# A four-layer graph network on one core: the summing pass of layer 1 with three slots and GpSimd

### What does this kernel compute?

```python
def _L1_gnn_ref(x, edge_index, edge_attr, W1, b1, ln_g, ln_b, W2, b2, eps):
    row, col = (edge_index[0], edge_index[1])          # src, dst
    message = jax.nn.relu(x[col] + edge_attr)
    message_reduce = jax.ops.segment_sum(message, row, num_segments=x.shape[0])
    h = (1.0 + eps) * x + jax.nn.relu(message_reduce)
    ...
```

### What does the change do?

The slots are three (`DEEP`) in place of two; the waits and the number of units in one turn of the loop follow from that. The three one-hot slots lie in `msg_all`. `lo` goes from VectorE to GpSimd. `mid` runs one unit behind on ScalarE. The numbers 0 to 127 are copied once into a PSUM bank, and `mark` reads them there.

```diff
--- before.py
+++ after.py
@@ -64,7 +64,8 @@
 WHOLE = 1.5 * 2.0 ** 23
 CUT = 7
 UNITS = TILES * TILES // CUT
-PER = 2 * CUT
+DEEP = 3
+PER = 2 * DEEP * CUT
 LAST = N_EDGES // GE
 LAST_P = (N_EDGES - LAST * GE) // SUB
 assert TILES % CUT == 0 and (N_EDGES - LAST * GE) % SUB == 0 and GROUPS - LAST <= SLOTS
@@ -241,9 +242,9 @@
     cell_buf = [parts_all[:, b * TILES * ROW:(b + 1) * TILES * ROW] for b in range(2)]
     msum = acc[:, NPAD - TILES * D:]
     HOTW, SPW = CUT * P // 2, CUT * 3 * D // 2
-    hot_n = [scratch[:, b * HOTW:(b + 1) * HOTW].bitcast(BF16) for b in range(2)]
-    three = [scratch[:, 2 * HOTW + b * SPW:2 * HOTW + (b + 1) * SPW].bitcast(BF16) for b in range(2)]
-    rem = [scratch[:, 2 * HOTW + 2 * SPW + b * CUT * D:2 * HOTW + 2 * SPW + (b + 1) * CUT * D] for b in range(2)]
+    hot_n = [msg_all[:, s * HOTW:(s + 1) * HOTW].bitcast(BF16) for s in range(DEEP)]
+    three = [scratch[:, s * SPW:(s + 1) * SPW].bitcast(BF16) for s in range(DEEP)]
+    rem = [scratch[:, DEEP * SPW + s * CUT * D:DEEP * SPW + (s + 1) * CUT * D] for s in range(DEEP)]
 
     w_pq = [sb(f"w_pq{l}", [D + 1, 2 * HID]) for l in (0, 2, 3)]
     w_pq = {0: w_pq[0], 2: w_pq[1], 3: w_pq[2]}
@@ -1621,13 +1622,16 @@
     def sum_pass():
 
         cell_in = [Tally(sem(f"m_cell_in{b}")) for b in range(2)]
-        hot_ready, hi_ready, rem_ready, mid_ready, three_ready, seg_done, out_done = (
+        hot_ready, hi_ready, rem_ready, mid_ready, three_ready, seg_done, out_done, iota_out = (
             Tally(sem(f"m_{n}")) for n in ("hot_ready", "hi_ready", "rem_ready", "mid_ready", "three_ready",
-                                           "seg_done", "out_done"))
+                                           "seg_done", "out_done", "iota_out"))
 
         def unit(k, i):
 
-            return i * PER + k, i * 2 + k // CUT, k % CUT, k // CUT % 2, k % 2
+            return i * PER + k, i * 2 * DEEP + k // CUT, k % CUT, k // CUT % 2, k % DEEP
+
+        def cells_in(eng, k, i):
+            cell_in[k // CUT % 2].wait(eng, 16 * (i * DEEP + k // CUT // 2 + 1))
 
         def m_of(b, u):
             return cell_buf[b][:, u * CUT * ROW:(u + 1) * CUT * ROW].rearrange("p (t w) -> p t w", w=ROW)[:, :, 0:D]
@@ -1656,24 +1660,19 @@
             def _(dve):
                 def mark(k, i):
                     n, c, u, b, s = unit(k, i)
-                    cell_in[b].wait(dve, 16 * (i + 1))
-                    seg_done.wait(dve, n - 1)
+                    cells_in(dve, k, i)
+                    seg_done.wait(dve, n - DEEP + 1)
                     of = cell_buf[b].bitcast(BF16)[:, u * CUT * 2 * ROW:(u + 1) * CUT * 2 * ROW]\
                         .rearrange("p (t w) -> p t w", w=2 * ROW)[:, :, 2 * D:2 * D + 1]
                     nc.vector.tensor_tensor(hot_n[s].rearrange("p (t n) -> p t n", n=P), of.to_broadcast((P, CUT, P)),
-                                            iota_n[:, None, :].to_broadcast((P, CUT, P)), ALU.is_equal)\
+                                            bank[6][:, None, 0:P].to_broadcast((P, CUT, P)), ALU.is_equal)\
                         .then_inc(hot_ready.sem, 1)
 
                 def left(k, i):
                     n, c, u, b, s = unit(k, i)
                     hi_ready.wait(dve, n + 1)
-                    three_ready.wait(dve, n - 1)
+                    three_ready.wait(dve, n - DEEP + 1)
                     nc.vector.tensor_tensor(rem3(s), m_of(b, u), part(s, 0), ALU.subtract).then_inc(rem_ready.sem, 1)
-
-                def lo(k, i):
-                    n, c, u, b, s = unit(k, i)
-                    mid_ready.wait(dve, n + 1)
-                    nc.vector.tensor_tensor(part(s, 2), rem3(s), part(s, 1), ALU.subtract).then_inc(three_ready.sem, 1)
 
                 def result(k, i):
                     n, c, u, b, s = unit(k, i)
@@ -1683,15 +1682,17 @@
                                                 bank[b][:, 0:3 * D].rearrange("p (k d) -> p d k", k=3), AX.X, ALU.add)\
                             .then_inc(out_done.sem, 1)
 
-                over(dve, [(0, mark), (0, left), (1, lo), (3, result)], PER, UNITS, 1)
+                nc.vector.tensor_copy(bank[6][:, 0:P], iota_n[:, :]).then_inc(iota_out.sem, 1)
+                iota_out.wait(dve, 1)
+                over(dve, [(0, mark), (0, left), (3, result)], PER, UNITS, 1)
                 out_done.wait(dve, TILES)
 
             @block.scalar
             def _(act):
                 def hi(k, i):
                     n, c, u, b, s = unit(k, i)
-                    cell_in[b].wait(act, 16 * (i + 1))
-                    seg_done.wait(act, n - 1)
+                    cells_in(act, k, i)
+                    seg_done.wait(act, n - DEEP + 1)
                     nc.scalar.activation(part(s, 0), m_of(b, u), ACT.Copy).then_inc(hi_ready.sem, 1)
 
                 def mid(k, i):
@@ -1699,11 +1700,16 @@
                     rem_ready.wait(act, n + 1)
                     nc.scalar.activation(part(s, 1), rem3(s), ACT.Copy).then_inc(mid_ready.sem, 1)
 
-                over(act, [(0, hi), (0, mid)], PER, UNITS, 1)
+                over(act, [(0, hi), (1, mid)], PER, UNITS, 1)
 
             @block.gpsimd
             def _(pool):
-                hold(pool)
+                def lo(k, i):
+                    n, c, u, b, s = unit(k, i)
+                    mid_ready.wait(pool, n + 1)
+                    nc.gpsimd.tensor_tensor(part(s, 2), rem3(s), part(s, 1), ALU.subtract).then_inc(three_ready.sem, 1)
+
+                over(pool, [(0, lo)], PER, UNITS, 1)
 
             @block.tensor
             def _(pe):
```

### What did one profiled run look like?

One profiled execution on the slowest core, in us unless ns is written; L12 is line 12 of the kernel. 1 busy time (PEld: TensorE's weight loads), 2 busy tenths in 40 slices (PEclk: granted clock), 3 DMA queues, 4 the chain that ended last, 5 costly groups with the idle time before them and its releaser, 6 DMA issues. The chain is left out here.

```text
span 9925.5 us, 163910 instructions
## 1 busy us (share of the span) xinstructions
PE 6311.6 (64%) x33017; PEld 5418.7 (55%) x33017; DVE 4947.0 (50%) x12841; ACT 2322.8 (23%) x5687; POOL 5991.6 (60%) x6299
## 2 busy tenths in 40 slices
PE   5888888875555555433333655555557777777773
PEld 4777777764444444322222555555555566666661
DVE  4333333345555555555555322222222677777775
ACT  1111111114333333333333200000001233333330
POOL 3777777747777777600000377777774677777770
PEclk9999999985555555555555555555555555555555
DMA  3444444432222222211111111111111223222220
GB/s 101 125 122 122 124 122 124 123 80 68 67 67 67 67 67 67 65 66 63 62 66 53 30 41 41 41 41 41 41 41 37 82 83 83 82 83 83 82 83 10
DMA packets 725154, 722.53 MB, mean 73 GB/s; under 512 B 396209, under 2 KB 542662, under 8 KB 718798
## 3 DMA queue, kind: packets, MB, share of 16 engines
q1 hardware_dynamic: 473648, 329.43, 11.9%
q0 software_dynamic: 200608, 310.11, 11.5%
q10 hardware_dynamic: 50830, 82.24, 2.7%
HBM read 569.81 MB, written 151.97 MB: 73 GB/s over the span
## 5 line engine op out<-in xcount | busy, mean ns | idle before, releaser
L1077 POOL DMA_INDIRECT work<-p_tab,idx x4704 | 4459.4, 948 | 1749.2 <-issue 1429.1
L1113 PE MATMUL bank<-rows,stack_all 64*128 64x128 f32 (+1 forms) x9408 | 2391.5, 432 | 1545.3 <-DVE stack_all L1247 1542.5
L1113 PEld LDWEIGHTS bank<-rows,stack_all 64*128 64x128 f32 (+1 forms) x9408 | 2090.0, 324 | 1763.8 <-DVE stack_all L1247 1041.9
L1266 DVE TENSOR_TENSOR work<-work,bank 128x512 f32<-128x512 f32 (+1 forms) x1176 | 703.7, 598 | 2550.2 <-DMA work<-p_tab,idx 2549.9
L1511 POOL DMA_INDIRECT cells<-msg_all,idx_e x1564 | 1497.3, 957 | 550.7 <-issue 474.8
L1127 PE MATMUL bank<-onehot,msg_all 128*128 128x32 f32 (+2 forms) x9408 | 1592.3, 333 | 20.3 <-DVE onehot L1330 8.9
L1127 PEld LDWEIGHTS bank<-onehot,msg_all 128*128 128x128 f32 (+2 forms) x9408 | 1434.6, 258 | 241.7 <-issue 186.1
L1526 PE MATMUL bank<-rows,stack_all 32*128 32x64 f32 x3136 | 767.2, 422 | 902.0 <-ACT stack_all L1549 900.2
L1178 ACT ACTIVATE msg_all<-work 128x512 f32<-128x512 f32 (+1 forms) x784 | 410.6, 524 | 3566.7 <-DVE work L1266 3549.2
L1526 PEld LDWEIGHTS bank<-rows,stack_all 32*128 32x128 f32 x3136 | 696.2, 323 | 983.4 <-ACT stack_all L1549 732.8
L1717 PE MATMUL bank<-work 128*128 128x192 bf16 x2401 | 438.6, 358 | 859.9 <-DVE work L1676 803.0
(11 more groups left out here) (192 smaller groups left out, 6386.1 us busy)
## 6 DMA issues: line engine op xcount, KB each, us to landing
stack_all<-dst_f SPq DMA_DIRECT2D x1568, 64.0 KB
cells<-zero_row ACTq DMA_DIRECT2D x98, 796.2 KB
parts<-cells SPq DMA_DIRECT2D x49, 1592.5 KB, 6.6
work<-p_tab,idx POOLq DMA_INDIRECT x4704
stack_all<-in_feat_cols SPq DMA_DIRECT2D x784, 64.0 KB
work<-in_edge SPq DMA_DIRECT2D x392, 128.0 KB
cells<-msg_all,idx_e POOLq DMA_INDIRECT x1564
idx<-in_src_tiles SPq DMA_DIRECT2D x1176, 2.0 KB
```

Of the source, the lines that this page charges most:

```text
L1077: pool.indirect_dma_start(z[q][:, j * hid:(j + 1) * hid], None, p_tab[layer], bass.IndirectOffsetOnAxis(ap=idx[q][:, j:j + 1], axis=0))\
L1113: mm = nc.tensor.matmul(bank[q % 2][:, j * hid:(j + 1) * hid], stack[q][0:depth, j * P:(j + 1) * P], rows[q][0:depth, 0:hid], start=True, ...
L1266: nc.vector.tensor_tensor(z[q][:, 0:SUB * hid], z[q][:, 0:SUB * hid], bank[q % 2][:, 0:SUB * hid], ALU.add).then_inc(c["z_ready"].sem, 1)
```

### How long did it take before?

| what | us |
|---|---|
| median of three runs | 9932.27 |
| lowest and highest | 9926.38, 9932.74 |
| the profiled execution | 9927.25 |
| its span | 9925.5 |
| the summing pass in it | about 4202 to 5463 |
| of 4202 to 5463: PE busy | 437.70 |
| VectorE (DVE) busy | 750.75 |
| ScalarE (ACT) busy | 393.25 |
| GpSimd (POOL) busy | 0.00 |

### What happened to the run time?

Change in run time: -5.1%.

The kernel after takes 9425.01 us (median of four runs, 9417.75 to 9426.89), the kernel before 9932.51 us (9926.38 to 9934.07). The ratio is 0.9489 with a 95% interval from 0.9472 to 0.9505: 507 us less.

The account below looks back on a forecast made before the run. It took a chain through ScalarE's order to bound the summing pass: 1.9 to 2.0 us a unit, 650 to 690 us in place of 1261, so 9932 less 585 gives 9347 us, range 9285 to 9450.

Parts of the forecast that it names:

- the old round was serial: Summing pass before the change: matmuls 1.38 us, then VectorE 2.3 us, close on themselves at 3.70 us a unit, no engine full.
- the meeting of the first subtraction with GpSimd's: Summing pass: VectorE's remainder of the next unit and GpSimd's subtraction both read SBUF at once; 0.1 us a unit allowed.
- about 1.6 us of work a unit: VectorE in the summing pass: 1.01 + 0.54 us and a seventh of a small reduction, so not expected to set the pace.
- its two rows: One-hot's operand source: 896 elements in 1.09 us from SBUF, 392 in 562 ns with PSUM numbers, called the same rate.
- The chain through ScalarE's order: Summing pass: two roundings, GpSimd's subtraction, matmuls and hand-overs, 3.8 us for two units, 1.9 a unit, set the pace.
- GpSimd's own cost: GpSimd's subtraction of 448 elements in the summing pass, taken as 1133 ns from an earlier row.
- the strongest case for a slower kernel: GpSimd's subtraction slowed by VectorE and mixed types to about 5 us: 3.8 us a unit, 9970 us; slower had chance 0.02.
- the cells: Load of the cells in the summing pass, 6.6 us, said to still fit into seven units, 13 us.

### Why was the prediction right in its direction and 78 us too low?

**The main cause.** The kernel is 507 us faster because the matmuls of a unit no longer stand in one closed round with all of VectorE's work: a unit took 3.689 us before and 2.203 us after, 343 times. With three slots, the later second rounding and the row numbers in PSUM, but with all the subtractions on VectorE, the kernel took 9371.55 us, 0.9452 (0.9436 to 0.9468) of the kernel before, while the whole change took 0.9489 (0.9472 to 0.9505) of it. So three slots with ScalarE's new order suffice for the gain; what each of the two is worth alone was not measured. GpSimd's subtraction on top of them costs 0.10 us a unit. With two slots and the old order it is a help of its own (0.957 of the kernel before, one run); that this is so because the last subtraction leaves VectorE's order is argued, not shown.

**Where the forecast lay.** It gave 9347 us, 585 us less than before, which leaves 676 us for the pass, 1.98 us a unit. The pass took 753 us: 77 of the 78 us of the miss. The range, 9285 to 9450, held the time, in part by luck: the path that set the pace was not the one that was forecast, and its 2.20 us a unit happened to lie near enough.

**That the old round was serial** held: matmuls 1.38 us and VectorE 2.3 us made 3.70 us, and no engine was full. With only the slots and ScalarE's order, or only GpSimd's subtraction, a unit took 2.1 or 2.45 us.

**The step that failed** is the term for the meeting of the first subtraction with GpSimd's, for which 0.1 us a unit was allowed. With about 1.6 us of work a unit VectorE was not to set the pace; it was busy 750.82 of 754 us. That work was indeed not the limit: a small reduction, 0.27 us once in seven units, did not lengthen the round of 2.20 us. What filled VectorE was the hold-up of the first subtraction, and the round that set the pace ran through it: ScalarE's second rounding, GpSimd's subtraction, and the rest of the next first subtraction on VectorE. The subtraction's time on VectorE, from its start to the next instruction's, went from 0.54 to 1.20 us: 0.66 us a unit. It starts 0.24 us after GpSimd's subtraction in six units of seven (0.50 us where the reduction comes before it) and ends 0.49 us after GpSimd's end, because GpSimd is released by the rounding that follows the subtraction of the unit before: the ring places the two on top of each other. The forecast saw that they would meet, but treated it as a small slowdown rather than as an exclusion. With the rounded part read from PSUM, so that this subtraction had only one operand in SBUF, it took 0.62 us inside GpSimd's 1.03 us, and the kernel 9284.96 us, 0.9364 of the kernel before, in spite of one more ScalarE instruction a unit. A unit took 1.844 us in place of 2.203: in the pace the hold-up costs about 0.36 us a unit, where 0.1 was allowed.

The Trainium skill, "SBUF — State Buffer", section "Who interferes with whom", says that a VectorE instruction with two SBUF inputs contends with a GpSimd instruction that reads SBUF, and that one with at most one SBUF input, outside VectorE's 2-port modes, doesn't. The trace agrees: VectorE's next instruction started 1.20 us after the subtraction with two operands in SBUF, 0.54 us after it with one. The section also calls the shared ports an exclusive lock: the instruction that comes second is blocked, not throttled. A kernel like the one after, but with the one-hot reading the row numbers from SBUF again, agrees: GpSimd's subtraction, released 0.58 us or 0.31 us before the one-hot ended, ended 0.89 and 0.90 us after it. It shows that the hold-up works both ways, and what reading the row numbers from PSUM is worth beside GpSimd: without it that kernel took 9481.71 us, 0.956 of the kernel before (one run), 0.21 us a unit more. The one-hot itself gains little from PSUM, as was forecast: 1.07 us in place of 1.09. The forecast called the rates of its two rows the same, but per element they are 1.22 and 1.43 ns; with the subtraction's 0.62 us for 448 elements they fit, as an estimate, about 0.15 us for the instruction and 1.05 ns an element.

**The chain through ScalarE's order** was forecast at 1.9 us a unit. In the kernel after it is not what sets the pace. Where the hold-up was taken away, the pace was 1.844 us and the second rounding waited 1.1 us in 343 units for the subtraction; there the chain is the limit: 3.68 us for two units where 3.8 were forecast, and 0.1 us of that is GpSimd's subtraction, taken too long.

**GpSimd's own cost** was taken as 1133 ns and measured 1032 ns. So the strongest case for a slower kernel, a subtraction of about 5 us, did not come. TensorE's granted clock (0.50) and the matmuls (1.28 us for seven) were as before, and VectorE waited 6.7 us in all for the cells.

### What carries over to other kernels?

When work goes from VectorE to GpSimd, list which operands both read from SBUF at the same time. If the VectorE instruction has two there and meets the GpSimd instruction in each round, add the rest of GpSimd's length to VectorE, not a few per cent (here 0.66 us for the 0.79 us that GpSimd still had to run); one operand in PSUM took the whole hold-up away here. Before moving work at all, see whether a further buffer and a change of order open the round: here they gave more than the slots, the order and the move together (2.11 against 2.20 us a unit).

A held-up instruction looks busy. An engine at 100% whose instruction of unchanged shape has doubled in length isn't full of work; compare the spacing of starts with a run in which the other engine is idle. And see whether more work on the full engine lengthens the round; here the reduction did not.

### What did the runs show of the hardware that was not expected?

The hold-up is the whole overlap less about 0.13 us, in every case looked at here. The first subtraction ended 0.47 to 0.49 us after GpSimd's end, and, with the row numbers in SBUF, GpSimd's subtraction 0.9 us after the one-hot's end, each 0.13 us less than its own length (0.62 and 1.03 us), whether the overlap was 0.3 or 0.6 us. With two slots the first subtraction met GpSimd's for 0.14 us or less in 144 units and stayed at 0.62 us; in the two units with the longest overlaps, 0.52 and 0.61 us, it took 1.00 and 1.10 us.

With all subtractions on VectorE the records of its instructions grew slowly, from 0.62 us at the start of the pass to 1.07 us at about 4730 us for the first subtraction and from 1.09 to 1.53 us for the one-hot, and then stayed so, at an unchanged spacing of 0.54 and 1.00 us. VectorE was busy without a gap there, and GpSimd had nothing to do. In the kernel after, where VectorE's records also show no gap, they did not grow (1.28 us early and late). Why the records grow is open; the pace of 2.106 us a unit goes by the spacing.
